# V and the softmax weights of the second column half as float16 parts, a second set of adjacency buffers, and projections between the transposes of x

## The chip, the core and the metric

The kernel runs on one core of a Trainium2 chip. The metric is device microseconds of one execution. Engines are named as in the profile: PE is TensorE, PEld its weight loads, DVE is VectorE, ACT is ScalarE, POOL is GpSimd, SP is SyncE, which here only issues DMAs.

## What is computed

Graph attention with 8 heads of 64 channels over 4096 nodes, a residual and a layer norm:

```python
adj = jnp.maximum(adjacency_matrix, jnp.eye(n))
keys = jnp.einsum('nj,hjk->hnk', x, Wks)        # x is 4096 x 256
queries = jnp.einsum('nj,hjk->hnk', x, Wqs)
values = jnp.einsum('nj,hjk->hnk', x, Wvs)
atts = jnp.einsum('hqk,hmk->hqm', queries, keys) / 8 - 1e16 * (1.0 - adj)
atts = jax.nn.softmax(atts, axis=-1)
y = jnp.einsum('hqm,hmk,hko->qo', atts, values, Wo)
out = _layernorm(x + y)
```

## The kernel before

**Two blocks of code.** `projections` turns x, projects keys, queries and values and writes them to scratch in HBM; `attention` does the rest. Between them every engine meets at a barrier.

**Projections.** x is turned in 8 chunks of 512 rows: PE transposes a chunk (L336), ACT and DVE each copy one half of it out of PSUM (L396, L435). DVE also takes the largest absolute value of each chunk (L432). When all 8 are turned, `scales` on PE (L348 to L356) sums the absolute weights of V, and `scale_weights` on DVE (L453 to L466) divides the V weights by a bound, so that V fits float16. Then come 8 chunks of 12 pieces: 8 tiles of keys and queries (`qk`, two 128x512 float32 matmuls each, L382) and 4 blocks of V (`v`, two such matmuls each, L365), a block of V behind every two tiles. Each tile is split by ACT and DVE into a float32r part and bfloat16 parts (L418, L420, L487) and stored by SP. V is kept as (high, low) pairs. For the chunks 0 to 3 both parts are float16 (`v_f`, 1 MB of stores a chunk). For the chunks 4 to 7 the pair is kept twice, in float32r and in bfloat16 (`v_hl`, `v_bf`, L411, L412, L478, L480), and SP stores 2 MB and 1 MB a chunk. SP issues the adjacency loads of the first row block ahead of the last chunk and those of the second behind it.

**Attention.** There are 64 rounds: 4 pairs of heads times 16 groups of 256 query rows (two row blocks of 128). A round has four rows, u = 0 to 3: head 0 with block 0 and 1, then head 1 with block 0 and 1. A row has 8 steps of 512 key columns, so a round has 32 steps. In each step PE computes scores with one float32r matmul (L856) and two bfloat16 ones (L861) into one of two PSUM tiles, and DVE adds the mask (L1039). ACT takes the exponential.

**The first 2048 columns of a row** (`row_f`) are split into two float16 parts: the high one by ACT (L968), the low one by POOL (`second_part`, L753). SP turns them with DMA transposes (`turn_part`, L659): 4 for each row, part 0 and part 1 times two column pieces, so 16 in a round. PE multiplies them by V in `parts_times_v` (L909) 28 steps and more behind the scores; piece 0 needs the first and the third transpose of a row. DVE may write into `row_f` again when POOL has made the low part of the row two rows before.

**The last 2048 columns** (`row_t`) are turned by PE (L876), and each 128x512 tile is split into a float32r `high` (ACT, L976) and a bfloat16 `low` (DVE, L1059). `high_times_v` (L885) multiplies high by the float32r V, `low_times_v` (L894) low by the bfloat16 V. Both belong to every second step, so to 16 of the 32.

**Masks.** In the rounds 0 to 14 the masks of the next round are made from the adjacency matrix: SP loads 8 parts of 512 KB (`load_adj`, L86) into four `stage` buffers, so that the second row block's part k goes where the first one's part k was; POOL turns each into a bfloat16 mask (`make_part`, L112), clears the diagonal (`finish_mask`) and stores it. From round 15 on the masks are loaded from that scratch (L99). In the last 16 rounds the layer norm is done as well.

**SP's order** is written out in `round_`: q of head 1, the four transposes of row 3 of the round before, two adjacency loads, the four of row 0, two adjacency loads, q of head 0, row 1 with three adjacency loads between, row 2 with one. When the pair of heads changes, k, the cross terms and V of each head (`load_v`, L633 to L635: 1 MB and twice 512 KB) are loaded too.

## Time and profile before

| | us |
|---|---|
| median of 3 runs | 2975.72 (2972.46 to 2978.43) |
| the profiled execution | 2976.14 |
| its span, first to last instruction | 2974.5 |
| PE busy | 2755.2 (93%) |
| ACT busy | 2291.1 (77%) |
| DVE busy | 2228.8 (75%) |
| POOL busy | 1428.9 (48%) |

Times in the rows further down are in microseconds from the start of the span, durations of one instruction in ns. Matmuls are pipelined and the profile models their ends, so starts are compared with starts. "Granted clock" (PEclk) is the clock of PE that the throttle granted, 1.00 for 2.4 GHz and 0.5 for 1.2 GHz. The DMA share is the mean over 16 DMA engines, and can exceed 1 where packets overlap.

### The profile page before, as it was taken

What the parts mean: (1) busy time and instruction counts of PE and PEld (TensorE: products, weight loads), DVE (VectorE), ACT (ScalarE), POOL (GpSimd) and SP (SyncE); (2) the same over time, 40 slices, a digit from 0 to 9 for tenths busy, and PEclk for the clock granted to TensorE, in tenths of its full rate; (3) what the DMA queues carried; (4) which work ended last, traced back from release to release, by engine and by line L of the source; (5) the groups of instructions that cost most, each with busy time, mean ns of one, the idle gap of its engine ahead of it and who ended that gap; (6) DMA issues with size and microseconds to landing.
All of it is one profiled execution on the core that took longest, in us unless ns stands there. A gap on an engine that the chain in (4) does not pass through costs nothing.

```text
span 2974.5 us, 75680 instructions
## 1 busy us (share of the span) xinstructions
PE 2755.2 (93%) x19430; PEld 2112.0 (71%) x19430; DVE 2228.8 (75%) x6364; ACT 2291.1 (77%) x3430; POOL 1428.9 (48%) x946
## 2 busy tenths in 40 slices
PE   7985889898888999999999799999999999999997
PEld 4433667676766777777777677777777777777776
DVE  4444767676777778888888688888887788888886
ACT  2554766676777778888888688888887799888886
POOL 1004666566666344444444344444444355554554
PEclk9997999999999999999999899999999999999999
DMA  4799999999999988888889988888889988888884
GB/s 151 274 355 259 239 228 235 231 244 234 237 243 247 244 185 184 187 184 184 182 180 194 237 179 182 183 175 181 177 181 227 220 170 171 174 181 173 181 171 103
DMA packets 1242314, 607.24 MB, mean 204 GB/s; under 512 B 1106336, under 2 KB 1172896, under 8 KB 1236384
## 3 DMA queue, kind: packets, MB, share of 16 engines
q1 hardware_dynamic: 1226272, 535.49, 82.0%
q0 software_dynamic: 16000, 71.31, 7.5%
q14 instruction: 31, 0.25, 0.0%
q8 instruction: 11, 0.18, 0.0%
HBM read 237.50 MB, written 96.47 MB: 112 GB/s over the span
## 4 chain that ended last, share of the span: by engine, by line
PE 51%; SPq 18%; issue 12%; DVE 4%; DMA 3%; POOL 1%; DVEq 1%; ACT 1%; POOLq 0%; ACTq 0%
SPq L659 13%; PE ps_s L856 11%; PE ps_s L861 10%; PE ps_t L876 10%; PE ps_oy L909 9%; PE ps_oy L885 4%; PE ps_oy L894 4%; PE ps_oy L918 2%; SPq L86 2%; DMA turned<-part 1%; DMA mask<-mask_scr 1%; DMA stage<-in_adj_dram 1%; DVE total L1082 1%; SPq L76 1%; DVE ext L1039 1%
## 5 line engine op out<-in xcount | busy, mean ns | idle before, releaser
L753 POOL TENSOR_TENSOR part<-row_f,part 128x1024 f16<-128x1024 f32 x512 | 1095.5, 2144 | 887.9 <-ACT part L968 886.5
L856 PE MATMUL ps_s<-k_sb,q_sb 128*128 128x512 f32 x2048 | 1012.1, 494 | 131.8 <-DVE ext L1039 76.4
L1039 DVE CUSTOM_DVE_ANT_0 row_t<-ps_s,mask 128x512 f32<-128x512 f32 x1024 | 702.6, 687 | 397.2 <-PE ps_s L861 310.3
L954 ACT ACTIVATE row_f<-row_f,nmax 128x1024 f32<-128x1024 f32 x512 | 588.9, 1150 | 419.0 <-DVE nmax L1051 418.8
L909 PE MATMUL ps_oy<-turned,vf_sb 128*128 128x256 f16 x4096 | 789.8, 275 | 50.6 <-DMA turned<-part 50.5
L1039 DVE CUSTOM_DVE_ANT_0 row_f<-ps_s,mask 128x512 f32<-128x512 f32 x1024 | 683.9, 686 | 197.6 <-PE ps_s L861 92.2
L861 PE MATMUL ps_s<-kx_sb,qx_sb 128*128 128x256 bf16 x4096 | 817.3, 282 | 0.0
L1059 DVE TENSOR_TENSOR low_w<-ps_t,high_w 128x512 bf16<-128x512 f32 x1024 | 702.4, 686 | 6.3 <-ACT high_w L976 6.2
L976 ACT CAST high_w<-ps_t 128x512 fp32r<-128x512 f32 x1024 | 566.6, 575 | 121.2 <-PE ps_t L876 121.0
L876 PE MATMUL ps_t<-ident,row_t 128*128 128x128 f32 x4096 | 625.8, 276 | 1.9 <-ACT row_t L958 1.8
L856 PEld LDWEIGHTS ps_s<-k_sb,q_sb 128*128 128x128 f32 x2048 | 395.2, 193 | 213.8 <-DVE ext L1039 140.7
L968 ACT CAST part<-row_f 128x1024 f16<-128x1024 f32 x512 | 535.6, 1046 | 0.1
L958 ACT ACTIVATE row_t<-row_t,nmax 128x2048 f32<-128x2048 f32 x256 | 513.0, 2004 | 0.0
L876 PEld LDWEIGHTS ps_t<-ident,row_t 128*128 128x128 f32 x4096 | 490.0, 143 | 14.6 <-ACT row_t L958 2.5
L885 PE MATMUL ps_oy<-high_w,v_sb 128*128 128x256 f32 x2048 | 498.7, 325 | 0.5 <-ACT high_w L976 0.4
L861 PEld LDWEIGHTS ps_s<-kx_sb,qx_sb 128*128 128x128 bf16 x4096 | 238.1, 99 | 333.5 <-issue 210.0
L909 PEld LDWEIGHTS ps_oy<-turned,vf_sb 128*128 128x128 f16 x4096 | 402.8, 99 | 94.4 <-issue 56.5
L894 PE MATMUL ps_oy<-low_w,vb_sb 128*128 128x256 bf16 x2048 | 406.3, 280 | 2.9 <-DVE low_w L1059 2.9
L885 PEld LDWEIGHTS ps_oy<-high_w,v_sb 128*128 128x128 f32 x2048 | 313.8, 194 | 13.6 <-ACT high_w L976 1.0
L112 POOL TENSOR_SCALAR mask<-stage 128x1024 bf16<-128x1024 f32 x128 | 133.3, 1043 | 362.4 <-DMA stage<-in_adj_dram 272.1
L1039 DVE DVE_READ_ACCUMULATOR2_ANT ext<- 128x1 f32 x2048 | 170.4, 83 | 0.0
L894 PEld LDWEIGHTS ps_oy<-low_w,vb_sb 128*128 128x128 bf16 x2048 | 119.3, 99 | 49.7 <-DVE low_w L1059 3.7
(77 smaller groups left out, 1439.4 us busy)
## 6 DMA issues: line engine op xcount, KB each, us to landing
mask<-mask_scr SPq DMA_DIRECT2D x192, 512.0 KB, 4.4
stage<-in_adj_dram SPq DMA_DIRECT2D x128, 512.0 KB, 5.6
mask_scr<-mask POOLq DMA_DIRECT2D x32, 1024.0 KB, 5.8
turned<-part SPq DMA_TRANSPOSE x1024, 3.8
y_scr<-total POOLq DMA_DIRECT2D x48, 256.0 KB, 5.9
total<-y_scr POOLq DMA_DIRECT2D x48, 256.0 KB, 4.2
q_scr<-high SPq DMA_DIRECT2D x32, 256.0 KB, 2.3
q_sb<-q_scr SPq DMA_DIRECT2D x128, 64.0 KB, 4.1
```

Of the source, the lines that this page charges most:

```text
L753: nc.gpsimd.tensor_tensor(part[1][u % 2][:, cols], row_f[u % 2][:, cols], part[0][u % 2][:, cols], ALU.subtract).then_inc(second_done, 1)
L856: nc.tensor.matmul(ps_s[s % S_RING][:], q_sb[h][:, b * P:(b + 1) * P], k_sb[:, c * S_W:(c + 1) * S_W], start=True, stop=False)
L861: last = nc.tensor.matmul(ps_s[s % S_RING][:, k * w:(k + 1) * w], qx_sb[h][:, b * P:(b + 1) * P], kx_sb[h][:, c * S_W + k * w:c * S_W + (k ...
L876: last = nc.tensor.transpose(ps_t[t % T_RING][:, k, b * P:(b + 1) * P], row_t[QB * h + b][:, (2 * j + k) * P:(2 * j + k + 1) * P], ident[:])
L885: last = nc.tensor.matmul(ps_oy[h][:, 0, :], v_sb[h][:, 2 * j + k, :], high[t % RING][:, k, :], start=False, stop=False)
L894: last = nc.tensor.matmul(ps_oy[h][:, 0, :], vb_sb[h][:, 2 * j + k, :], low[t % RING][:, k, :], start=False, stop=(j == TILES - 1 and k == 1))
L909: last = nc.tensor.matmul(ps_oy[h][:, 0, :], vf_sb[h][:, n, :], turned[s][h][:, n, :], start=(n == 0 and s == 0), stop=False)
L954: nc.scalar.activation(tile, tile, ACT.Exp, bias=nmax[:, u:u + 1], scale=-1.0, accum_out=sums[:, u, k:k + 1]).then_inc(f_done, 1)
L968: nc.scalar.copy(part[0][u % 2][:, cols], row_f[u % 2][:, cols]).then_inc(first_done, 1)
L976: nc.scalar.copy(high[t % RING][:], ps_t[t % T_RING][:]).then_inc(high_done, 1)
L1039: nc.vector.tensor_tensor_reduce(row[:, at * S_W:(at + 1) * S_W], ps_s[m % S_RING][:], mask[b][:, c * S_W:(c + 1) * S_W], 1.0, 3e38, ALU.a ...
L1059: nc.vector.tensor_tensor(low[t % RING][:], ps_t[t % T_RING][:], high[t % RING][:].bitcast(F32), ALU.subtract).then_inc(low_done, 1)
```

## The change

- V is kept as float16 pairs for all chunks, in one scratch tensor and one buffer `v_sb` for each head (1 MB, one DMA, instead of 2 MB in three). The stores of V in the chunks 4 to 7 are 1 MB each. `high` and `low` of the last 2048 columns are float16.
- There are eight `stage` buffers, four for each row block. SP issues the adjacency loads at other places.
- In chunk 0 the tiles of keys and queries lie between the transposes of x; behind them come `scales` and the four blocks of V. The chunks 1 to 7 keep their order.

```diff
-        self.stage = [sb(f"stage{k}", [P, N // PARTS]) for k in range(PARTS)]
+        self.stage = [[sb(f"stage{b}{k}", [P, N // PARTS]) for k in range(PARTS)] for b in range(QB)]
...
 def load_adj(sp, sh, adj_rows, n, g, b, k):
-    before = PARTS * (QB * n + b - 1) + k + 1
-    if due(before):
-        sp.wait_ge(sh.part_made, before)
+    if due(n):
+        sp.wait_ge(sh.part_made, PARTS * (QB * (n - 1) + b) + (k + 1))
...
-def in_turn(tiles, blocks):
+def in_turn(n, tiles, blocks, chunks):
+    if n == 0:
+        return ([item for t in range(tiles) for item in [("qk", t)] + [("x", t + 1)] * (t + 1 < chunks)]
+                + [("scales", 0)] + [("v", b) for b in range(blocks)])
...
             def chunk(n):
-                for kind, t in in_turn(TILES, CB):
+                for kind, t in in_turn(n, TILES, CB, CHUNKS):
                     if kind == "v":
                         make_v(n, t)
+                    elif kind == "x":
+                        turn_x(t)
+                    elif kind == "scales":
+                        scales()
...
-            for n in range(CHUNKS):
-                turn_x(n)
-            scales()
+            turn_x(0)
...
+                    if kind == "x":
+                        copy_x(t)
+                    if kind == "scales":
+                        weights_without_signs()
+                        spread()
+                        scale_weights()
...
-                            nc.vector.tensor_tensor(v_hl[u][:, :, t, 1, :], heads(ps_v[t % 2]),
-                                                    v_hl[u][:, :, t, 0, :].bitcast(F32), ALU.subtract)
-                            nc.vector.tensor_tensor(v_bf[u][:, :, t, 1, :], heads(ps_v[t % 2]),
-                                                    v_bf[u][:, :, t, 0, :], ALU.subtract).then_inc(v_low, 1)
...
-        high = [sb(f"high_w{s}", [P, 2, G], F32R) for s in range(RING)]
-        low = [sb(f"low_w{s}", [P, 2, G], BF16) for s in range(RING)]
+        high = [sb(f"high_w{s}", [P, 2, G], F16) for s in range(RING)]
+        low = [sb(f"low_w{s}", [P, 2, G], F16) for s in range(RING)]
...
             def load_v(p, h):
-                sp.dma_start(v_sb[h][:].bitcast(F32), scr["v"][2 * p + h]).then_inc(v_in[h], 16)
-                sp.dma_start(vb_sb[h][:], scr["vb"][2 * p + h]).then_inc(v_in[h], 16)
-                sp.dma_start(vf_sb[h][:], scr["vf"][2 * p + h]).then_inc(v_in[h], 16)
+                sp.dma_start(v_sb[h][:], scr["v"][2 * p + h]).then_inc(v_in[h], 16)
...
+                def last_row_loads(n):
+                    if n % 2 == 1:
+                        next_adj(0, n // 2)
+
+                def first_row_loads(n):
+                    if n % 2 == 1:
+                        next_adj(0, 2 + n // 2)
+
                 def second_row_loads(n):
                     if n % 2 == 1:
                         next_mask(0, n // 2)
-                    if n in (0, 2, 3):
-                        next_adj(1, (0, 0, 1, 2)[n])
+                    if n > 0:
+                        next_adj(1, n - 1)
...
-                    turn_row(i - 1, 3)
-                next_adj(0, 0)
-                next_adj(0, 1)
-                turn_row(i, 0)
-                next_adj(0, 2)
-                next_adj(0, 3)
+                    turn_row(i - 1, 3, last_row_loads)
+                else:
+                    next_adj(0, 0)
+                    next_adj(0, 1)
+                turn_row(i, 0, first_row_loads)
...
-                    last = nc.tensor.matmul(ps_oy[h][:, 0, :], v_sb[h][:, 2 * j + k, :], high[t % RING][:, k, :],
+                    last = nc.tensor.matmul(ps_oy[h][:, 0, :], v_sb[h][:, F_BLOCKS + 2 * j + k, :], high[t % RING][:, k, :],
```

**SP, round 1** (the rounds to 14 have the same order). `turned01` and `turned11` with `part01` and `part11` are the high and low parts of row 3 of the round before; `turned00` and `turned10` with `part00` and `part10` those of row 0; x2 are the two column pieces. Before:

```order
L76 DMA qx_sb1<-qx_scr 64x256 x2
L659 DMA_TRANSPOSE turned01<-part01 128x8x128 x2
L659 DMA_TRANSPOSE turned11<-part11 128x8x128 x2
L86 DMA stage0<-in_adj_dram 128x1024
L86 DMA stage1<-in_adj_dram 128x1024
L659 DMA_TRANSPOSE turned00<-part00 128x8x128 x2
L659 DMA_TRANSPOSE turned10<-part10 128x8x128 x2
L86 DMA stage2<-in_adj_dram 128x1024
L86 DMA stage3<-in_adj_dram 128x1024
L74 DMA q_sb0<-q_scr 64x256
```

SP in the same place now, the first digit of a stage buffer being its row block:

```order
L76 DMA qx_sb1<-qx_scr 64x256 x2
L641 DMA_TRANSPOSE turned01<-part01 128x8x128 x2
L85 DMA stage00<-in_adj_dram 128x1024
L641 DMA_TRANSPOSE turned11<-part11 128x8x128 x2
L85 DMA stage01<-in_adj_dram 128x1024
L641 DMA_TRANSPOSE turned00<-part00 128x8x128 x2
L85 DMA stage02<-in_adj_dram 128x1024
L641 DMA_TRANSPOSE turned10<-part10 128x8x128 x2
L85 DMA stage03<-in_adj_dram 128x1024
L74 DMA q_sb0<-q_scr 64x256
```

The first adjacency load moved ahead of the third and fourth transpose of row 3, and the third one ahead of the low parts of row 0.

**PE, the end of the transposes of x**, where `ps_x` and `ps_v` with `xin` are a chunk being turned. Before:

```order
L336 MATMUL ps_v<-ident,xin 128x128 x8
L348 MATMUL ps_x<-w_abs,ones 128x512 x2
L352 MATMUL ps_x<-ones,w_abs 128x2 x16
L356 MATMUL ps_x<-x_diag,ones 128x128
L382 MATMUL ps_p<-xT,wk_sb 128x512 x2
L382 MATMUL ps_p<-xT,wq_sb 128x512 x2
L365 MATMUL ps_v<-wv_sb,xT 128x512 x2
```

PE around the same work now:

```order
L322 MATMUL ps_v<-ident,xin 128x128 x8
L376 MATMUL ps_p<-xT,wq_sb 128x512 x2
L334 MATMUL ps_x<-w_abs,ones 128x512 x2
L338 MATMUL ps_x<-ones,w_abs 128x2 x16
L342 MATMUL ps_x<-x_diag,ones 128x128
L351 MATMUL ps_v<-wv_sb,xT 128x512 x8
```

The two tiles that lay between `scales` and the first block of V are now ahead of `scales`, and the four blocks of V of chunk 0 follow each other.

**DVE at that place.** `w_abs` are the absolute weights that `scales` needs, and `low<-ps_p,high` is the last piece of a tile. Before:

```order
L435 COPY xT<-ps_v 128x512
L441 SCALAR_TENSOR_TENSOR w_abs<-wv_sb 128x16x64 x2
L432 TENSOR_REDUCE x_max<-xin 128x1
L435 COPY xT<-ps_x 128x512
L432 TENSOR_REDUCE x_max<-xin 128x1
```

DVE now:

```order
L423 COPY xT<-ps_v 128x512
L477 SCALAR_TENSOR_TENSOR low<-ps_p,high 128x512
L429 SCALAR_TENSOR_TENSOR w_abs<-wv_sb 128x16x64 x2
L434 TENSOR_REDUCE x_max<-x_max 128x1
L436 TENSOR_SCALAR x_diag<-ident,x_max 128x128
L441 TENSOR_REDUCE x_top<-ps_x 128x1
```

The absolute weights moved from behind chunk 1 to behind the last tile of chunk 0.

## Rows read from the trace of the kernel before

**Rows 1.** The page: chain of work that ended last, shares by line.

```profile
SPq L659 13%; PE ps_s L856 11%; PE ps_s L861 10%; PE ps_t L876 10%; PE ps_oy L909 9%; PE ps_oy L885 4%; PE ps_oy L894 4%; PE ps_oy L918 2%; SPq L86 2%; DMA turned<-part 1%; DMA mask<-mask_scr 1%; DMA stage<-in_adj_dram 1%; DVE total L1082 1%; SPq L76 1%; DVE ext L1039 1%
```

**Rows 2.** Busy time by stretch: stretch, length, engines, granted clock, DMA share, GB/s.

```profile
150.00:200.00 50.00, 50.00 (x118) 22.22 (x117) 26.02 (x39) 31.58 (x59) 0.00 (x0) 1.00 1.03 350
242.70:297.80 55.10, 40.24 (x222) 24.67 (x223) 34.29 (x105) 33.19 (x46) 29.09 (x25) 0.87 1.01 263
297.80:963.20 665.40, 582.94 (x4157) 455.96 (x4156) 465.14 (x1350) 474.35 (x702) 428.83 (x365) 0.94 1.03 238
1094.80:1640.80 546.00, 539.17 (x4110) 430.56 (x4108) 458.99 (x1337) 467.61 (x700) 259.79 (x140) 1.00 0.87 185
1640.80:1740.50 99.70, 87.64 (x629) 69.01 (x629) 69.21 (x200) 67.73 (x101) 37.13 (x22) 0.91 0.93 213
2388.30:2953.60 565.30, 551.12 (x4124) 432.36 (x4124) 465.62 (x1390) 505.85 (x742) 295.07 (x169) 1.00 0.81 171
```

**Rows 3.** Busy time of L1082 alone, four instructions a round.

```profile
297.80:963.20 665.40, 24.26 (x56) 0.94 1.03 238
```

**Rows 4.** PE in a full-speed round, in order of time: start, busy, line, tiles.

```profile
1207.58 0.60 PE L876 MATMUL ps_t<-ident,row_t 128*128 128x128 f32 x4
1208.01 0.38 PE L909 MATMUL ps_oy<-turned,vf_sb 128*128 128x256 f16 x2
1208.15 0.47 PE L856 MATMUL ps_s<-k_sb,q_sb 128*128 128x512 f32 x1
...
1208.70 0.38 PE L909 MATMUL ps_oy<-turned,vf_sb 128*128 128x256 f16 x2
1208.83 0.48 PE L885 MATMUL ps_oy<-high_w,v_sb 128*128 128x256 f32 x2
1209.16 0.39 PE L894 MATMUL ps_oy<-low_w,vb_sb 128*128 128x256 bf16 x2
1209.31 0.48 PE L856 MATMUL ps_s<-k_sb,q_sb 128*128 128x512 f32 x1
```

**Rows 5.** The page: weight loads of L909 and L885, busy and mean ns.

```profile
L909 PEld LDWEIGHTS ps_oy<-turned,vf_sb 128*128 128x128 f16 x4096 | 402.8, 99 | 94.4 <-issue 56.5
...
L885 PEld LDWEIGHTS ps_oy<-high_w,v_sb 128*128 128x128 f32 x2048 | 313.8, 194 | 13.6 <-ACT high_w L976 1.0
```

**Rows 6.** DVE and PE at the start, in order of time.

```profile
12.89 2.36 DVE L441 SCALAR_TENSOR_TENSOR w_abs<-wv_sb 128x1024 f32<-128x1024 f32 x2 [0.67 <-DMA wv_sb<-in_L_gnn_Wvs_dram]
...
42.74 3.62 PE L382 MATMUL ps_p<-xT,wk_sb 128*128 128x512 f32 x4
...
42.98 0.29 DVE L453 TENSOR_REDUCE x_top<-ps_x 128x1 f32<-128x128 f32 x1 [10.76 <-PE ps_x L356]
...
49.51 1.98 PE L365 MATMUL ps_v<-wv_sb,xT 128*128 128x512 f32 x4 [0.94 <-DVE wv_sb L466]
```

**Rows 7.** The end of the projections and the first score, in order of time.

```profile
208.35 0.60 ACT L418 ACTIVATE high<-ps_p 128x512 fp32r<-128x512 f32 x1 [6.40 <-DMA kx_sb<-low]
...
242.79 0.77 PE L856 MATMUL ps_s<-k_sb,q_sb 128*128 128x512 f32 x1 [31.65 <-PEq L154]
```

**Rows 8.** Waits between 297.8 and 963.2: us, times, longest.

```profile
POOL mask L112 <- DMA stage<-in_adj_dram: 63.2, 30, 6.2
DVE row_f L1039 <- POOL part L753: 52.9, 14, 6.7
...
PE ps_s L856 <- DVE ext L1039: 47.2, 14, 6.3
...
PE ps_oy L909 <- DMA turned<-part: 32.8, 20, 3.1
```

**Rows 9.** Waits of SP's queue in the same stretch.

```profile
SPq L654 <- POOL part L753: 2.4, 3, 1.6
```

**Rows 10.** PE in a mask-making round, the wait for the third transpose of row 3.

```profile
637.54 0.45 PE L909 MATMUL ps_oy<-turned,vf_sb 128*128 128x256 f16 x2 [2.10 <-DMA turned<-part]
```

**Rows 11.** DVE behind the reload of V inside 1640.8 to 1740.5.

```profile
1700.85 0.69 DVE L1039 CUSTOM_DVE_ANT_0 row_f<-ps_s,mask 128x512 f32<-128x512 f32 x1 [5.92 <-DMA mask<-mask_scr]
```

96 lines of the change are left out of this document (36 added, 60 removed).

## The prediction, made before the changed kernel had run

> **What bounds the kernel now.** I read the chain of work that ended last first, then busy time by stretch, then the waits of one stretch. The chain [rows 1] names two things: PE's matmuls, and SP's queue at L659, the DMA transposes. The stretches [rows 2] show that these two hold at different times. From 1094.8 to 1640.8 PE is busy for 539.17 of 546.0 us at full clock, while DVE, ACT and the DMA engines (share 0.87) have room: PE bounds it. L1082 runs four times a round and 56 times in such a stretch [rows 3], so the stretch holds 14 rounds of 39.0 us. The stretch from 2388.3 (busy 551.12 of 565.3, 40.4 us a round) is nearly the same, and one like the first lies between them. That makes 42 rounds in which PE's own time counts. From 297.8 to 963.2 masks are made, and 14 rounds take 665.4 us, 47.5 each. There the DMA share is 1.03 and SP waited for other engines for only 2.4 us in total [rows 9]: its queue moves as fast as the DMA engines take the work. PE pays: 47.2 + 32.8 = 80 us of waits, 5.7 a round [rows 8], and a granted clock of 0.94, which costs 0.06 x 665 = 40 us, 2.9 a round. 39.0 + 5.7 + 2.9 is the 47.5.
>
> The sum is made against the profiled execution, 2976.1 us, of which 2974.5 are its span. The median, 2975.7, is the same within 0.4 us, so no correction is made.
>
> **Float16 for the last 2048 columns.** Taken away on PE: the float32r form of two matmuls (L885) in each of 16 steps of a round; nothing is added. Four matmuls of the plain kind start in 1208.01 - 1207.58 = 0.43 us, and a float16 pair ahead of L856 takes 1208.15 - 1208.01 = 0.14 us [rows 4]. The six of L909, L885 and L894 take 1209.31 - 1208.70 = 0.61 us. If all are of the plain kind they take 0.43 + 0.14 = 0.57 us. That saves 0.04 us, 16 times a round: 0.6 us. Over 42 rounds it is **25 us**, all on PE's path. Starts are rounded to 0.01 us, so the bounds are 0.03 and 0.05 us, 20 and 34 us; if in the last 14 rounds something beside PE decides, 17 us. DVE, next in line, is busy for 458.99 of 546.0 us and ACT for 467.61 [rows 2], so neither takes over. The splits keep their sizes and engines; a narrower output leaves ACT's and DVE's passes as they are, since both read float32 from PSUM. I cost them at nothing, and 0.6 us a round more is what they could take before PE's gain is gone.
>
> The weight load of L885 falls from 194 to 99 ns [rows 5], and yet I count nothing for it: L885's two matmuls and the next start fit into 0.33 us, though their two loads sum to 0.39 us, so loads run beside matmuls. The Trainium skill (Perfetto Trace Analysis, Identifying the Most-Contended Engine) says to judge TensorE by the share of its weight loads and not by matmul busy time. By that rule the load is 430.56 of 546.0 us, PE has a fifth of its time free, and what is shortened is the load; that is the third rival below. The starts of rows 4 speak against it here.
>
> **V at half the size.** When the pair of heads changes, V of each head is loaded ahead of a mask, 2 MB before and 1 MB now. DVE waited 5.92 us for that mask [rows 11]. The two rounds took 99.7 us, 21.7 more than two full-speed ones, at clock 0.91 [rows 2]. The DMA engines moved 350 GB/s where they were full, so 1 MB is 3 us. The wait becomes 3 us, and less of the following time is at half clock, for which I take 2 us of the 9 (0.09 x 99.7) lost there. That is 5 us at each of three changes, **15 us** (bounds 9 and 24). The very first V loads shrink from 4 to 2 MB, 6 us of transfer ahead of the first transposes; the first round took 55.1 us, so I take **4 us** (0 to 6).
>
> **Projections.** Before, the last transposes of x ended 10.8 us ahead of the first tile, at 31.9: the bound for the V weights took PE 10.8 us, in which DVE waited [rows 6]. DVE needed 49.5 - 43.0 = 6.5 us more, which two tiles covered (PE idle 0.94). PE ended at 242.79 - 31.65 = 211.1 [rows 7], so the 94 tiles and V blocks from 49.5 on took 1.72 us each. Now eight tiles lie between the transposes. At 1.2 GHz they are 3.4 us each (3.62 us for one with its end [rows 6]), 27 us, at 2.4 GHz 14. Part of this fills waits for x. The eighth ends between 36 and 52; I take 40. But what was hidden is now bare. DVE forms the absolute weights only behind the last tile: the split of that tile costs two ACT passes of 0.60 and a DVE pass of 0.69 [rows 7, 11], the weights 2.4 us [rows 6]; then the bound, 5.4 us at full clock or 10.8 at half (I take 8), then 6.5 us with nothing between. V starts at 40 + 1.9 + 2.4 + 8 + 6.5 = 59, and the 88 pieces left take 151 us, and 2 for a clock that fell while PE waited: PE ends at 212. So this part gains nothing by itself: +1 us.
>
> What follows does gain. The stores of V fall from 3 to 1 MB in four chunks, 8 MB that were moved while the DMA share was 1.03 [rows 2]. ACT's wait of 6.40 us for a stored tile near the end [rows 7] goes nearly, and the adjacency parts land sooner. Of the 31.7 us from PE's last projection to the first score I take 7 off (0 to 10). Together **6 us** less, between 14 less and 10 more.
>
> **Adjacency buffers and order.** The new buffers take away a wait of SP that was never paid: the 2.4 us of rows 9 are all at another line. So only the order counts. What is paid for late parts is a chain: POOL waits for a part (63.2 us), DVE for POOL's low parts (52.9), PE for DVE (47.2, 14 times, once a round) [rows 8]. It is the second block's parts that come last, and their places among the transposes are as before but for the first of them, which now stands one transpose later. The first block's loads move forward by one to two transposes, so a little idle DMA time is filled. Bytes and number of transfers are the same. I take 0.5 us a round, **7 us**. From above: if POOL's wait went wholly, 3.4 us of PE's wait and half the clock loss, 4.9 us a round, 69 us. From below: see the second rival.
>
> **Sum:** 2976 - 25 - 15 - 4 - 6 - 7 = **2919 us**.
>
> **Rivals.** First, the masks are made in time, and PE's wait for DVE once a round goes: up to 62 us more than in my sum, 2857; half of it gives 2888. For it speaks that this wait is in all 14 rounds; against it, that the share of 1.03 leaves little to fill and that the late loads stay where they were.
>
> Second, the slower side. An adjacency load of 512 KB, 1.5 us at 350 GB/s, now stands in SP's queue ahead of the third and fourth transpose of row 3. PE waits for the third already, 2.10 us in one round [rows 10] and 32.8 us in all [rows 8]. If that wait grows by the 1.5 us, is doubled by back-pressure, and brings another 3.4 us at half clock (1.7 us), a round is 4.7 us longer instead of 0.5 shorter: 14 x 5.2 = 73 us above my sum, 2992 us. The kernel is slower than before from (57 - 7) / 14 = 3.6 us a round on. Against it speaks that the round ends on SP's queue, so a wait of PE early in it can be made up. The Trainium skill (DMA: Bandwidth & Descriptors, Queues, rings and completion order) says that each DMA engine takes a queue's descriptors in order; by it the third transpose can't pass the load, which is this rival's first step, and the trace's wait on that transpose agrees with it.
>
> Third, the weight loads of float32r bound PE: 32 a round x 0.095 us x 42 = 128 us instead of 25, 2816 us. The starts speak against it.
>
> Fourth, float16 or the smaller V gives back less than taken, or the projections lose their 10 us: 2945 to 2970.
>
> **How the numbers follow.** My case, 2895 to 2945: 0.58. Masks in time, 2857 to 2895: 0.16. Fourth: 0.12. Within 0.2% (6 us, about what a measurement of this kernel can tell from no change): 0.05. Second, over 2982: 0.06. Third: 0.03. So faster 0.89, same 0.05, slower 0.06. The range 2868 to 2960 leaves out the third and the second, the same, and some of the outer parts of the first and fourth: it holds 0.8.
>
> **What would show it.** In the changed profile: 38.4 us a round where PE is full, with L885 starting at the pace of L909; 47 us a round where masks are made, with PE's wait for DVE still once a round; a wait for the mask of about 3 us behind each reload of V; V's first block at about 59 us and the first score at about 237. The forecast is wrong if mask-making rounds leave 46 to 49 us, if full-speed rounds stay at 39.0, or if the first score comes after 245.

## The result, and the profile after

The changed kernel takes 2960.9 us (median of 20 runs, 2944.0 to 2975.6); the one before took 2972.6 us beside it (20 runs, 2960.4 to 2985.4). The ratio is 0.996, 95% interval 0.9944 to 0.9977. The forecast was 2919, the range 2868 to 2960: the gain is 12 us and not 57, and the time lies 0.9 us above the range.

The profiled execution took 2961.6 us, 14.5 less than that of before. Busy time by stretch of the changed kernel, cut at the same places of the work as [rows 2]: stretch, length, PE, PEld, DVE, ACT, POOL, granted clock, DMA share, GB/s.

```profile
243.50:293.10 49.60, 40.23 (x226) 24.64 (x227) 34.38 (x105) 32.47 (x45) 29.01 (x24) 0.92 0.94 250
293.10:978.00 684.90, 577.51 (x4160) 449.21 (x4159) 466.04 (x1352) 472.76 (x703) 427.91 (x365) 0.94 1.02 231
1101.60:1644.80 543.20, 534.24 (x4114) 424.88 (x4113) 459.39 (x1337) 467.64 (x700) 259.72 (x142) 1.00 0.88 185
1644.80:1735.80 91.00, 83.95 (x626) 65.93 (x624) 69.23 (x200) 67.80 (x101) 37.11 (x22) 0.96 0.92 210
2374.80:2939.30 564.50, 545.07 (x4124) 425.66 (x4124) 465.60 (x1390) 505.75 (x742) 294.70 (x169) 1.00 0.81 171
```

Set against rows 2, stage by stage, with the term of the forecast. A round is counted from one load of `total` by POOL to the next:

| stage | before, us | after, us | change | forecast |
|---|---|---|---|---|
| to the first score | 242.8 | 243.5 | +0.7 | -6 |
| first round | 55.0 | 49.6 | -5.4 | -4 |
| 14 mask-making rounds | 665.4 | 684.9 | +19.5 | -7 |
| three changes of the pair of heads | 332.8 | 310.4 | -22.4 | -15 |
| 42 other rounds | 1657.5 | 1650.8 | -6.7 | -25 |

Three things stand out: the masks, which cost where they were to gain; the rounds bound by PE, with a quarter of their gain; and the projections. The three together are 52 us worse than forecast (26.5, 18.3 and 6.7), and the first round and the changes of the pair 9 us better, which makes the miss of some 42 us.

**The mask-making rounds.** Waits from 293.1 to 978.0 of the changed kernel (us, times, longest), to be read beside [rows 8].

```profile
POOL mask L111 <- DVE ext L1028: 126.4, 19, 13.3
PE ps_oy L898 <- DMA turned<-part: 53.7, 22, 6.1
PE ps_s L845 <- DVE ext L1028: 53.6, 41, 9.3
DVE row_f L1028 <- POOL part L742: 52.6, 15, 9.5
POOL mask L111 <- DMA stage<-in_adj_dram: 51.5, 19, 8.4
```

PE's wait for a transpose rose from 32.8 to 53.7 us, its wait for DVE from 47.2 to 53.6. Most of the first is now on the third transpose of row 3: 44 of the 53.7 us by the head whose matmuls wait, where it was 8.5 of 32.8. POOL waits for its data less than in rows 8 (51.5 after 63.2), but 126.4 us for DVE, which must be through with a mask before POOL may write over it.

**The rounds that PE bounds** went from 39.0 to 38.8 us in 28 of the 42; the last 14, with the layer norm, gained 0.8 us in all (565.3 to 564.5). PE in one of the 28, start, busy, line and tiles, beside [rows 4]; left out are further steps.

```profile
1204.51 0.38 PE L898 MATMUL ps_oy<-turned,v_sb 128*128 128x256 f16 x2
1204.73 0.38 PE L874 MATMUL ps_oy<-high_w,v_sb 128*128 128x256 f16 x2
1204.95 0.38 PE L883 MATMUL ps_oy<-low_w,v_sb 128*128 128x256 f16 x2
1205.08 0.47 PE L845 MATMUL ps_s<-k_sb,q_sb 128*128 128x512 f32 x1
...
1209.31 0.47 PE L845 MATMUL ps_s<-k_sb,q_sb 128*128 128x512 f32 x1
1210.84 0.51 PE L845 MATMUL ps_s<-k_sb,q_sb 128*128 128x512 f32 x1 [0.16 <-DVE ext L1028]
```

The six matmuls take 1205.08 - 1204.51 = 0.57 us, the 0.57 of the forecast, and the weight load of L874 is now 99 ns. But at 1210.84 PE waits for DVE, and that step of the scores lasts 1.53 us. This is DVE just ahead:

```profile
1208.58 0.69 DVE L1048 TENSOR_TENSOR low_w<-ps_t,high_w 128x512 f16<-128x512 f32 x1
1209.25 0.86 DVE L1071 SCALAR_TENSOR_TENSOR total<-ps_oy,rinv,total 128x256 f32<-128x256 f32 x2
1210.10 0.68 DVE L1028 CUSTOM_DVE_ANT_0 row_f<-ps_s,mask 128x512 f32<-128x512 f32 x1
```

Twice a round two accumulations of the output (0.86 us) stand between the passes that PE needs. On average DVE has room, 459.39 of 543.2 us, but not here. The kernel before had the same delay at the same place, a step of 1.48 us:

```profile
1203.13 0.87 DVE L1082 SCALAR_TENSOR_TENSOR total<-ps_oy,rinv,total 128x256 f32<-128x256 f32 x2
1203.24 0.47 PE L856 MATMUL ps_s<-k_sb,q_sb 128*128 128x512 f32 x1
1204.72 0.19 PEld L856 LDWEIGHTS ps_s<-k_sb,q_sb 128*128 128x128 f32 x1 [0.36 <-DVE ext L1039]
```

These are the lengths of single steps, from the start of one score matmul (L856, now L845) to the next, in us, each the median of 13 rounds of the first such stretch. `short_add` is a kernel of the next section in which the burst is cut short.

| step | before | changed | short_add |
|---|---|---|---|
| ordinary, with `high` and `low` | 1.156 | 1.120 | 1.120 |
| ordinary, without | 1.125 | 1.120 | 1.120 |
| the two with the burst | 1.498, 1.486 | 1.542, 1.527 | 1.170, 1.396 |
| one further, 8 steps behind the second | 1.177 | 1.300 | 1.155 |
| the round | 38.98 | 38.73 | 38.08 |

The ordinary steps gained 0.46 us a round, 0.21 of which went again into three steps that wait for DVE.

**The start.** PE around the end of the transposes of x, beside [rows 6], and the first score, beside [rows 7].

```profile
40.89 1.88 PE L376 MATMUL ps_p<-xT,wq_sb 128*128 128x512 f32 x4
47.03 3.75 PE L334 MATMUL ps_x<-w_abs,ones 128*128 128x512 f32 x4 [4.26 <-DVE w_abs L429]
50.58 6.83 PE L338 MATMUL ps_x<-ones,w_abs 128*128 128x2 f32 x32
64.60 2.08 PE L351 MATMUL ps_v<-wv_sb,xT 128*128 128x512 f32 x2 [6.56 <-DVE wv_sb L454]
...
243.52 0.76 PE L845 MATMUL ps_s<-k_sb,q_sb 128*128 128x512 f32 x1 [24.81 <-PEq L155]
```

V starts at 64.6 us, not at 59. The last tile ended near 42.8 and not at 40; PE then waited 4.26 us for the absolute weights, took 11 us for the bound (to 58.03) at half clock, and waited 6.56 us for DVE's scaling. The granted clock (0.88, then 0.50) from two stretches of the changed kernel, 30 to 47 and the bound itself; columns as in the first fence:

```profile
30.00:47.00 17.00, 9.63 (x36) 5.24 (x35) 11.01 (x15) 5.77 (x11) 1.50 (x2) 0.88 0.58 191
47.03:58.03 11.00, 11.00 (x38) 8.65 (x38) 0.24 (x1) 0.00 (x0) 0.00 (x0) 0.50 0.00 0
```

The time from PE's last projection (218.7) to the first score fell from 31.7 to 24.8 us, the 7 us that were forecast.

**Behind the reload of V** inside 1644.8 to 1735.8, beside [rows 11]:

```profile
1696.79 0.69 DVE L1028 CUSTOM_DVE_ANT_0 row_f<-ps_s,mask 128x512 f32<-128x512 f32 x1 [2.94 <-DMA mask<-mask_scr]
```

That is the 3 us forecast; the clock there is 0.96 after 0.91.

### The profile page after: what moved, and what is told of

The parts are those of the page before. It is cut to its first block, busy times and chain, and to the rows that moved or that the text cites. A ratio compares the mean times of both kernels' runs of the same rounds, so it can differ in the third digit from the quotient of the medians.

```text
span 2960.0 us, 75531 instructions
## 1 busy us (share of the span) xinstructions
PE 2719.3 (92%) x19430; PEld 2073.9 (70%) x19430; DVE 2219.5 (75%) x6348; ACT 2281.5 (77%) x3414; POOL 1427.3 (48%) x946
## 4 chain that ended last, share of the span: by engine, by line
PE 58%; SPq 16%; issue 6%; DMA 5%; ACT 4%; DVE 1%; POOL 0%; ACTq 0%; DVEq 0%; POOLq 0%
PE ps_s L845 12%; SPq L641 12%; PE ps_s L850 11%; PE ps_oy L898 11%; PE ps_t L865 10%; PE ps_oy L883 5%; PE ps_oy L874 5%; PE ps_oy L907 3%; DMA turned<-part 3%; SPq L85 2%; ACT row_f L943 1%; DMA mask<-mask_scr 1%; ACT row_t L947 1%; ACT part L957 1%; SPq L76 1%
## 5 line engine op out<-in xcount | busy, mean ns | idle before, releaser
L845 PE MATMUL ps_s<-k_sb,q_sb 128*128 128x512 f32 x2048 | 1005.5, 491 | 125.9 <-DVE ext L1028 88.2
L898 PE MATMUL ps_oy<-turned,v_sb 128*128 128x256 f16 x4096 | 789.0, 275 | 68.7 <-DMA turned<-part 68.7
L1048 DVE TENSOR_TENSOR low_w<-ps_t,high_w 128x512 f16<-128x512 f32 x1024 | 702.3, 686 | 8.8 <-ACT high_w L965 6.2
L965 ACT CAST high_w<-ps_t 128x512 f16<-128x512 f32 x1024 | 565.2, 575 | 130.1 <-PE ps_t L865 129.4
L845 PEld LDWEIGHTS ps_s<-k_sb,q_sb 128*128 128x128 f32 x2048 | 393.8, 192 | 220.1 <-DVE ext L1028 150.2
L898 PEld LDWEIGHTS ps_oy<-turned,v_sb 128*128 128x128 f16 x4096 | 402.5, 99 | 113.4 <-issue 75.5
L883 PE MATMUL ps_oy<-low_w,v_sb 128*128 128x256 f16 x2048 | 395.0, 275 | 3.3 <-DVE low_w L1048 3.3
L874 PE MATMUL ps_oy<-high_w,v_sb 128*128 128x256 f16 x2048 | 395.4, 275 | 0.5 <-ACT high_w L965 0.4
L883 PEld LDWEIGHTS ps_oy<-low_w,v_sb 128*128 128x128 f16 x2048 | 201.8, 99 | 29.4 <-DVE low_w L1048 4.6
L874 PEld LDWEIGHTS ps_oy<-high_w,v_sb 128*128 128x128 f16 x2048 | 202.2, 99 | 26.0 <-ACT high_w L965 1.1
```

The costliest lines, as they stand in the source:

```text
L845: nc.tensor.matmul(ps_s[s % S_RING][:], q_sb[h][:, b * P:(b + 1) * P], k_sb[:, c * S_W:(c + 1) * S_W], start=True, stop=False)
L874: last = nc.tensor.matmul(ps_oy[h][:, 0, :], v_sb[h][:, F_BLOCKS + 2 * j + k, :], high[t % RING][:, k, :], start=False, stop=False)
L883: last = nc.tensor.matmul(ps_oy[h][:, 0, :], v_sb[h][:, F_BLOCKS + 2 * j + k, :], low[t % RING][:, k, :], start=False, stop=(j == TILES - ...
L898: last = nc.tensor.matmul(ps_oy[h][:, 0, :], v_sb[h][:, n, :], turned[s][h][:, n, :], start=(n == 0 and s == 0), stop=False)
L965: nc.scalar.copy(high[t % RING][:], ps_t[t % T_RING][:]).then_inc(high_done, 1)
L1048: nc.vector.tensor_tensor(low[t % RING][:], ps_t[t % T_RING][:], high[t % RING][:], ALU.subtract).then_inc(low_done, 1)
```

## The experiments

Each is measured beside the kernel before on its own chip, where the medians of the latter lay between 2969.7 and 2970.6 us. Ratios are to it, so the changed kernel is 0.996. Edits are shown against the changed kernel unless something else is said.

**First set: which part of the change cost what.** `old_order` puts SP's loads back in the old order. `row3_first` puts back only those of row 3:

```diff
-                    turn_row(i - 1, 3, last_row_loads)
-                else:
-                    next_adj(0, 0)
-                    next_adj(0, 1)
+                    turn_row(i - 1, 3)
+                next_adj(0, 0)
+                next_adj(0, 1)
```

`old_order` has this and besides:

```diff
-                turn_row(i, 0, first_row_loads)
+                turn_row(i, 0)
+                next_adj(0, 2)
+                next_adj(0, 3)
...
-                    if n > 0:
-                        next_adj(1, n - 1)
+                    if n in (0, 2, 3):
+                        next_adj(1, (0, 0, 1, 2)[n])
```

> The changed kernel with SP's order of the adjacency loads as before (two ahead of row 0, two behind it, three in row 1, one in row 2); the eight buffers stay. In the changed kernel's profile the 14 mask-making rounds take 684.9 us, 19.5 more than before. Theory A, the order: the first load now stands ahead of the third transpose of row 3. Then this kernel has about 665 us there and a time of about 2942 us, 0.994 of the changed kernel. Theory B, the order does nothing and the 19.5 us come from chance or from the float16 part: 2961 us, the stretch at 675 to 695 us.

> The changed kernel with one thing undone: the first two adjacency loads stand behind the four transposes of row 3 again. The loads of the other rows stay at their new places. If theory A holds and the third transpose of row 3 is what is late, PE's wait for transposes falls from 55 us over the 14 rounds to about 33, and the time is about 2942 us. If the places in row 0 or row 1 do the harm, it stays at 2961 us. Theory B expects 2961 us.

`f16_only` is the kernel before with one float16 V and float16 `high` and `low`, nothing else: four stage buffers, old order, old projections. Its lines are shown against the kernel before.

```diff
-        high = [sb(f"high_w{s}", [P, 2, G], F32R) for s in range(RING)]
-        low = [sb(f"low_w{s}", [P, 2, G], BF16) for s in range(RING)]
+        high = [sb(f"high_w{s}", [P, 2, G], F16) for s in range(RING)]
+        low = [sb(f"low_w{s}", [P, 2, G], F16) for s in range(RING)]
...
-                sp.dma_start(v_sb[h][:].bitcast(F32), scr["v"][2 * p + h]).then_inc(v_in[h], 16)
-                sp.dma_start(vb_sb[h][:], scr["vb"][2 * p + h]).then_inc(v_in[h], 16)
-                sp.dma_start(vf_sb[h][:], scr["vf"][2 * p + h]).then_inc(v_in[h], 16)
+                sp.dma_start(v_sb[h][:], scr["v"][2 * p + h]).then_inc(v_in[h], 16)
```

> The kernel before with the float16 part alone: V as float16 pairs in one tensor, high and low in float16. Adjacency buffers, SP's order and the projections stay as before. Theory A: full-speed rounds of 38.7 us (against 39.0), changes of the pair of heads 22 us shorter in sum, the first round 5 us shorter, the end of the projections about 8 us earlier, mask-making rounds unchanged: 2973 - 7 - 22 - 5 - 8 = 2931 us, so better than the whole change. Theory B, in which float16 itself lengthens the mask-making rounds: about 2950 us, with 680 us or more for the 14 rounds.

`early_second` leaves row 3 unbroken and asks for the second block's parts earlier: its first behind row 0, the others in row 1, none in row 2. The first block's last two loads also move up, behind the first and the third transpose of row 0, so it moves more than one thing.

> The changed kernel with another order that the eight buffers allow: the first two loads behind row 3, and each of the second block's four loads one transpose earlier than in either kernel. If what PE pays is POOL's wait for the second block's parts (47 us of PE's waits for DVE in the kernel before), the stretch of 14 rounds falls to about 640 us and the time to about 2920 us. If the DMA engines bound these rounds, moving a load helps nothing: 665 us and 2942 us. If a load ahead of a transpose of row 1 does the same harm as in row 3: 680 us, 2960 us.

| kernel | median, us | ratio, 95% interval |
|---|---|---|
| old_order | 2939.4 (6 runs) | 0.9904, 0.9885 to 0.9923 |
| row3_first | 2971.5 (12) | 1.001, 0.9996 to 1.0024 |
| f16_only | 2938.5 (6) | 0.9891, 0.9869 to 0.9914 |
| early_second | 2918.9 (5) | 0.9824, 0.9802 to 0.9845 |

So the order costs about 17 us against the old one (0.996 - 0.9904 of 2970), and the float16 parts alone gain 32. old_order, which has the new projections and the eight buffers besides, is no faster than f16_only (the intervals overlap): these two parts brought nothing. But the obvious culprit did not hold: with row 3 unbroken again the kernel is no faster, it is slower. And early_second, with the second block's parts asked for earlier, comes 20 us below the old order.

**Second set: one move at a time.** I took the load directly ahead of row 1's third transpose for the cause, and tested its place (`a10_back`: row3_first with the row 1 lines of old_order). `early_free` has no load directly ahead of an awaited third transpose of row 1 or 3, and the second block early:

```diff
                 def first_row_loads(n):
-                    if n % 2 == 1:
-                        next_adj(0, 2 + n // 2)
+                    next_adj(n // 2, (2, 3, 0, 1)[n])
...
-                    if n > 0:
-                        next_adj(1, n - 1)
+                    if n > 1:
+                        next_adj(1, n)
...
-                    if n == 0:
-                        next_adj(1, 3)
```

and row 3 as in row3_first.

> The changed kernel with row 3's four transposes unbroken and the second block's loads at the places of before; only the third adjacency load stays where the change put it, ahead of the low parts of row 0. Theory (a load costs when it stands directly ahead of the third transpose of row 1 or row 3): in row3_first the load of the second block's first part, moved directly ahead of the third transpose of row 1, made the 47.2 us of PE's waits at head 0, so here they fall to about 24, the 14 mask-making rounds take about 657 us (687 in row3_first) and the whole 2940. Rival (the third load's place in row 0 is what costs): the rounds stay at 680 to 690 us and the whole at 2970.

> The changed kernel with row 3 unbroken, the first block's two loads behind it, two loads of the first block's rest and the second block's first behind the second, third and fourth transposes of row 0, so that row 1 has loads only behind its third transpose and row 2 none: no load stands directly ahead of a third transpose of row 1 or 3, and the second block's parts are asked for earlier than in early_second. Theory (two prices: a load ahead of such a transpose, and late parts of the second block): PE's wait for DVE stays near the 10.5 us of early_second, the waits on transposes fall below its 57 us, the mask-making rounds take 620 to 633 us, the whole 2905 to 2916. Rival (the DMA engines' work alone sets these rounds, and early_second has already all there is): 635 us or more, 2919 or more. If eight parts issued early crowd out the third transposes of row 1 themselves: waits on transposes over 57 us and more than 640 us.

a10_back: 2948.5 us, 0.9917 (0.9892 to 0.9942), 23 us below row3_first, where about 30 were expected from row 1's place. early_free: 2900.0 us, 0.9756 (0.9727 to 0.9785), better than expected. Its 14 rounds and their waits:

```profile
290.50:919.30 628.80, 563.79 (x4163) 441.83 (x4161) 466.37 (x1354) 473.18 (x706) 428.33 (x365) 0.96 1.05 252
```
```profile
PE ps_oy L890 <- DMA turned<-part: 48.4, 18, 9.3
PE ps_s L837 <- DVE ext L1020: 15.0, 35, 4.6
POOL mask L111 <- DMA stage<-in_adj_dram: 14.2, 7, 4.7
```

PE's wait for DVE, once a round before, is 15.0 us in place of 53.6, and POOL's wait for its data 14.2 in place of 51.5: the chain part, mask, low parts, DVE, PE is nearly gone. But I had credited a10_back's gain to a wait at row 1's third transpose, and that wait stayed: 47.7 us at the head of rows 0 and 1, after 47.2. The gain had come in PE's wait for DVE, 28.8 us after 41.9. So the reading was not yet right, and I made the other moves from old_order, each alone and in pairs. `only_row3` adds the row 3 lines of the change to old_order, `only_row1` its row 1 lines; a10_back is row 0's move alone, `rows_3_1` and `rows_3_0` are pairs, row3_first is rows 0 and 1, the changed kernel all three. `old_again` is old_order once more on the last chip.

> The changed kernel with the old order of loads, except that row 3's transposes have the first load ahead of their third and the second behind their fourth: the change's first move alone. Base: the old order, 656.6 us in the mask-making rounds and 2939 us. Theory (a load directly ahead of the third transpose of row 3 delays PE there, as my second rival said): PE's wait at head 1 rises from 11 to some 40 us, the rounds take 670 to 680 us and the whole 2952 to 2962. Rival (it moves PE's wait from head 0 to head 1, and the sum stays): the wait at head 0 falls by what the one at head 1 gains, 650 to 660 us, the whole 2933 to 2943.

> The changed kernel with the old order of loads, except that the second block's first load stands behind the second transpose of row 1, directly ahead of the third, and not behind the first: the change's third move alone. Theory (this place costs, as putting it back brought 23 us between row3_first and a10_back): PE's wait for DVE rises by about 13 us, time at half clock by 25, the rounds take 675 to 682 us and the whole 2957 to 2965. Rival (it costs only in a queue that row 0's move has broken up already): 655 to 662 us and 2937 to 2945.

> The changed kernel with the loads of row 3 and of row 1 where the change put them and those of row 0 behind row 0 as before. Base 2939 us; row 3's move alone +11, row 1's alone -17. If moves add up: 2933 us and about 650 us of mask-making rounds. If row 1's move costs 23 us as soon as the queue is broken up anywhere ahead of it (as it did with row 0's): 2965 to 2975. Theory from the waits: POOL's last part of a mask decides PE's wait for DVE at the end of a round; in only_row1 POOL waits 50.9 us for the last two parts, in row3_first 78.1. Row 3's move delays the start of the masks, not the last loads, so the first case, 2928 to 2942.

> The changed kernel with the second block's first load back behind the first transpose of row 1, and the loads of rows 3 and 0 where the change put them. If moves add up: 2939 + 11 + 9 = 2959 us, mask-making rounds near 680. If row 1's move is what costs in a queue broken up by row 0's, as between row3_first and a10_back (23 us): some 20 us below the changed kernel, 2938 to 2945. The first is my forecast if the moves' costs are of one kind, the second if row 0's and row 1's form one pair.

> The changed kernel with the old order of loads, once more, on the chip of the two others. 2939 us within 3, with 650 to 660 us of mask-making rounds, if the chip makes no difference; the two others are compared with this run.

Waits are of the 14 mask-making rounds, in us. "Late stores" counts, of the 14 first mask stores of POOL (1 MB each), those that landed over 10 us behind their issue; these and the two parts of a wait by head are worked out from the single instructions in each trace.

| moved | kernel | median | ratio, 95% interval | POOL on DVE | PE on DVE | PE on transposes | late stores |
|---|---|---|---|---|---|---|---|
| none | old_order | 2939.4 | 0.9904, 0.9885 to 0.9923 | 85.6 | 48.0 | 36.4 | 2 |
| none | old_again | 2941.9 | 0.9902, 0.9886 to 0.9919 | 96.4 | 40.7 | 47.0 | 3 |
| 1 | only_row1 | 2922.0 | 0.9844, 0.9823 to 0.9865 | 84.5 | 15.9 | 57.9 | 0 |
| 0 | a10_back | 2948.5 | 0.9917, 0.9892 to 0.9942 | 83.6 | 28.8 | 62.5 | 2 |
| 3 | only_row3 | 2950.1 | 0.9929, 0.9907 to 0.9951 | 121.3 | 70.1 | 40.0 | 5 |
| 0, 1 | row3_first | 2971.5 | 1.001, 0.9996 to 1.0024 | 88.1 | 41.9 | 60.2 | 4 |
| 3, 1 | rows_3_1 | 2958.4 | 0.9957, 0.9941 to 0.9973 | 130.0 | 60.2 | 46.2 | 6 |
| 3, 0 | rows_3_0 | 2958.4 | 0.995, 0.9932 to 0.9967 | 139.6 | 54.5 | 39.0 | 5 |
| all | changed | 2960.9 | 0.996, 0.9944 to 0.9977 | 126.4 | 53.6 | 53.7 | 5 |

Several expectations missed: row 1's move gains 17 us alone and costs 23 on top of row 0's; with row 3's it should have given 2933 by addition and gave 2958. Rows 3 and 0 do add up (2959 by addition, 2958 measured), but the moves as a whole do not: all three would be 2942 and are 2961. But one thing holds in all four kernels with row 3's move, and in none of the others of the table: POOL waits 121 to 140 us for DVE instead of 84 to 96, and 5 or 6 of 14 stores are late instead of 0 to 4. The wait at the third transpose of row 3 is 37 to 44 us in these four (37.4, 39.7, 38.5, 44.2) and 11 to 20 in the others.

Each row of the table is one profiled execution, and not always a typical one: that of only_row3 took 2969.0 us, where its median is 2950.1. And three more kernels with all three moves, described further down, show what in this pattern belongs to the order:

| kernel, all three moves | profiled | 14 rounds | POOL on DVE | third transpose of row 3 | late stores | a round with one, without |
|---|---|---|---|---|---|---|
| changed | 2961.6 | 684.9 | 126.4 | 44.2 | 5 | 52.0, 47.2 |
| covered | 2931.2 | 665.3 | 120.4 | 48.5 | 1 | 50.0, 47.3 |
| plain_proj | 2967.4 | 695.4 | 136.2 | 41.0 | 7 | 51.8, 47.5 |
| short_add | 2924.5 | 674.2 | 129.3 | 41.2 | 3 | 51.2, 47.3 |

POOL's wait for DVE and the wait at row 3's third transpose stay where the order put them. The number of late stores does not: it goes from 1 to 7 with one order, and the 14 rounds go with it. So the late stores follow the length of these rounds from one execution to the next, but that row 3's move brings them is not shown.

The two waits alone are no price either. early_second and paired (below) leave row 3 unbroken and yet have 38.8 and 58.6 us of wait at its third transpose, 121.7 and 144.4 of POOL waiting for DVE, and 4 and 5 late stores, and they are faster than old_order. What they do not have is POOL's wait for its data (14.0 and 1.1 us, where the changed kernel has 51.5) and PE's wait for DVE (10.5 and 5.3).

**What a late store is.** In the changed kernel the nine rounds with an ordinary first store last 47.2 us with 2.3 us of PE waiting for DVE, the five with a late one 52.0 us with 6.5 us. Here are the issues of 5 us around one late and one ordinary store (kind, count, size, us to landing), from 806.4 to 811.4:

```profile
stage<-in_adj_dram SPq DMA_DIRECT2D x2, 512.0 KB, 11.6
mask_scr<-mask POOLq DMA_DIRECT2D x1, 1024.0 KB, 16.1
turned<-part SPq DMA_TRANSPOSE x2, 14.8
```

and from 756.0 to 761.0:

```profile
stage<-in_adj_dram SPq DMA_DIRECT2D x2, 512.0 KB, 6.5
mask_scr<-mask POOLq DMA_DIRECT2D x1, 1024.0 KB, 7.5
turned<-part SPq DMA_TRANSPOSE x2, 6.8
```

Here the loads and transposes of SP's queue that are under way with the late store come late too. What happens in POOL, DVE and PE in that round, 782.2 to 836.4, in order of the engines:

```profile
786.43 0.38 PE L898 MATMUL ps_oy<-turned,v_sb 128*128 128x256 f16 x2 [4.64 <-DMA turned<-part]
832.90 0.79 PE L845 MATMUL ps_s<-k_sb,q_sb 128*128 128x512 f32 x1 [9.29 <-DVE ext L1028]
795.86 1.04 POOL L111 TENSOR_SCALAR mask<-stage 128x1024 bf16<-128x1024 f32 x1 [8.74 <-DVE ext L1028]
824.46 1.04 POOL L111 TENSOR_SCALAR mask<-stage 128x1024 bf16<-128x1024 f32 x1 [8.41 <-DMA stage<-in_adj_dram]
832.15 0.69 DVE L1028 CUSTOM_DVE_ANT_0 row_f<-ps_s,mask 128x512 f32<-128x512 f32 x1 [9.54 <-POOL part L742]
```

PE waits 4.64 us for the third transpose of row 3; POOL gets the mask's buffer only at 795.86 and stores the mask at 807.36, in the midst of row 1's loads; the last part comes at 824.46, 8.41 us late, and DVE and PE wait for it. A late start of the store does not tell the late ones apart: in the changed kernel they are issued 26.0 us into their round on average and the others 24.4, with one of 26.2 and one of 29.4 among the others. In the traces of all kernels but no_adj, 266 first stores, I took what SP had in flight when POOL issued the store. Of the 38 that took 12 us or more, every one met at least one adjacency load and two transposes, 30 of them exactly load, transpose, load, transpose. Such a queue is no sufficient condition: 73 of 114 stores that met it landed within 10 us. What decides between them I don't know, and no run moves the store alone, so the collision is shown as a coincidence in the traces, not by an experiment that takes it away.

**How much the loads cost at all.** `no_adj` leaves out all adjacency loads of the rounds, so that only the eight issued in the projections remain (SP raises the semaphore instead; its expectation names a later start than the edit has); `paired` is early_free with the same loads two by two.

```diff
+    if due(n):
+        sp.sem_inc(sh.adj_in[b][k], 16)
+        return
```

> The changed kernel with the adjacency loads left out from the third round's masks on (POOL turns old data into masks, and PE, DVE and POOL do all their work). It bounds what the loads cost in the mask-making rounds, wherever they stand. Theory (the DMA engines' queue of loads and transposes is the limit there): the 14 rounds come down from 685 us to the 543 us of full-speed rounds plus what POOL's work still costs, 545 to 580, with next to no wait of PE for transposes. Rival (POOL's making of masks, not the transfers, sets the pace): over 620 us, with PE's wait for DVE still once a round.

> early_free with the same loads in pairs: two behind the second and two behind the fourth transpose of row 0, two behind the third of row 1. No transpose that PE waits for has more or fewer loads ahead of it than in early_free, but the loads break the transposes up three times a round instead of six. In the landings of the earlier runs a load behind a transpose lands 2.8 to 3.0 us after it, a load behind a load 1.4 us after. Theory (a lone load between transposes costs about 1.4 us of queue time more than one behind another load): up to 3 x 1.4 = 4 us a round of queue time less; with a part of that on PE's path the mask-making rounds fall from 629 to 590 to 615 us, the whole to 2870 to 2890. Rival (only how many loads stand ahead of a transpose counts): the rounds stay at 622 to 636 and the whole at 2900.

```profile
288.30:855.60 567.30, 544.49 (x4163) 430.26 (x4161) 465.24 (x1354) 469.83 (x704) 427.51 (x365) 1.00 0.80 176
```

Without the loads the 14 rounds of no_adj take 567.3 us (one execution; 2842 us in all), with all of POOL's work: the transfers and not POOL set the pace, and they cost 684.9 - 567.3 = 118 us, the clock's rise from 0.94 to 1.00 included. The DMA share falls to 0.80. paired was a miss: 2931.2 us, 0.9852 (0.9824 to 0.988), slower than early_free by 31 us. PE's wait for DVE is down to 5.3 us there, but it waits 70.7 us for transposes. Of these, 58.6 us are at the third transpose of row 3, after 41.2 in early_free, although no load stands directly ahead of it in either kernel. So of these two orders the one with single loads is better, but why is not shown.

**The rounds that PE bounds.** `short_add` cuts L1071 to 64 of 256 columns.

```diff
-                    last = nc.vector.scalar_tensor_tensor(out=total[:, b, :], in0=ps_oy[h][:, b, :],
+                    last = nc.vector.scalar_tensor_tensor(out=total[:, b, 0:64], in0=ps_oy[h][:, b, 0:64],
```

> The changed kernel with the four accumulations of the output (L1071, 128x256 each, twice a round in a burst of two) on 64 of 256 columns, so three quarters of that sum are left out. Theory (where PE bounds, the float16 gain of 0.6 us a round is 0.24 only because DVE comes late behind this burst twice a round and PE waits 0.17 us each time): the two PE waits go and the 14 full-speed rounds fall from 543.2 to about 538 us (38.4 a round). Rival (the 0.24 us is all that float16 gives, since the pace of the units is set elsewhere): they stay within 1 us of 543.2.

14 such rounds took 535.3 us (first stretch) instead of 543.2, 38.2 each; the whole 2924.5 (one execution). So the burst does hold PE up. But that 38.2 lies near the forecast 38.4 is luck: by the steps above short_add takes away 0.65 us a round, and most of that delay stood in the kernel before too, whose two burst steps of 1.498 and 1.486 us are 0.36 to 0.37 over the others. The kernel before was not run with the shorter burst.

**The projections.** `plain_proj` has the old order (x whole, then scaling, then tiles and V). `covered` keeps tiles between the transposes, makes the absolute weights behind chunk 1 and scales ahead of the last two tiles:

```diff
-        return ([item for t in range(tiles) for item in [("qk", t)] + [("x", t + 1)] * (t + 1 < chunks)]
-                + [("scales", 0)] + [("v", b) for b in range(blocks)])
+        return ([item for t in range(chunks - 2) for item in [("qk", t), ("x", t + 1)]]
+                + [("x", chunks - 1), ("scales", 0)] + [("qk", t) for t in range(chunks - 2, tiles)]
+                + [("v", b) for b in range(blocks)])
```

> The changed kernel with the projections in the old order: x is turned whole, then the V weights are scaled, then tiles and V blocks. Everything behind the barrier is as changed. Theory (the new order lays the scaling of the V weights bare and gives back what it fills, and the early first score of the float16-only kernel came from the old order): V starts at about 47 us, the first score at about 234 instead of 243.5, the whole 10 us less than the changed kernel, near 2951; the mask-making rounds stay at 685. Rival (the earlier first score comes with the old order of loads): the first score stays at 243.

> The changed kernel with the absolute V weights made behind chunk 1's copy, and the scaling of the V weights ahead of the last two tiles of chunk 0, which cover DVE's work on it. Theory (V starts at 64.6 us because this work lies bare): V starts near 52 and the first score comes near 232 to 236 us instead of 243.5, as early as with the old order or earlier. Rival (the waits of PE for x among the tiles, with its clock at half, are the larger part): the first score comes at 239 or later. The mask-making rounds stay at 675 to 695, and the whole comes 5 to 10 us below the changed kernel.

PE in plain_proj, and then in covered: V's first block and the first score.

```profile
48.36 1.98 PE L348 MATMUL ps_v<-wv_sb,xT 128*128 128x512 f32 x4 [1.88 <-DVE wv_sb L454]
...
234.32 0.76 PE L850 MATMUL ps_s<-k_sb,q_sb 128*128 128x512 f32 x1 [24.32 <-PEq L152]
```
```profile
56.81 7.13 PE L352 MATMUL ps_v<-wv_sb,xT 128*128 128x512 f32 x16 [1.98 <-DVE wv_sb L455]
...
232.60 0.77 PE L847 MATMUL ps_s<-k_sb,q_sb 128*128 128x512 f32 x1 [24.45 <-PEq L156]
```

The first score comes 9 and 11 us earlier, as expected. Of the whole less shows: 2958.6 us, 0.9944 (0.9923 to 0.9965), and 2952.5 us, 0.9942 (0.9917 to 0.9968). The intervals overlap that of the changed kernel, so neither is shown to be faster. In plain_proj's trace the mask-making rounds take 695.4 us, with 7 late stores, and in covered's 665.3, with 1: what these rounds vary by from one execution to the next is more than the 9 to 11 us looked for.

**The parts together.** `best` is early_free with the old projections, `best_covered` early_free with those of covered.

> early_free with the projections in the old order: what the two findings give together. If the two are independent, the first score at 234, the mask-making rounds as in early_free, and the whole 10 us less than early_free, 2895 to 2906. If instead a part of the 10 us comes back as later waits in the first rounds, less than 5 us below early_free.

> early_free with the projections of covered: tiles between the transposes of x, absolute weights made early, the scaling ahead of the last two tiles. If the parts add up: first score at 232 to 234 us, mask-making rounds at 610 to 629, the whole 2889 to 2895, level with best (2893). If the earlier first score is given back in later waits, as it was by half in the pairs run so far: 2895 to 2900.

best: 2893.2 us, 0.9745 (0.9714 to 0.9775). best_covered: **2887.8 us, 0.973 (0.9709 to 0.975)**, 83 us below the kernel before and 7 times the gain of the change as made. The two intervals overlap, so best_covered is not shown to be faster than best. Its mask-making rounds:

```profile
280.30:892.30 612.00, 557.08 (x4151) 436.85 (x4149) 463.75 (x1347) 470.95 (x702) 428.30 (x365) 0.97 1.05 258
```
```profile
PE ps_oy L892 <- DMA turned<-part: 43.6, 20, 4.6
PE ps_s L839 <- DVE ext L1022: 10.8, 37, 1.1
POOL mask L111 <- DMA stage<-in_adj_dram: 9.5, 5, 2.5
```

Neither has a late store, and the DMA engines move 258 GB/s where the changed kernel moves 231.

## Why the prediction missed, step by step

**Float16 for the last 2048 columns: mechanism right, size wrong.** The pace was right, 0.57 us for the six matmuls. Forecast 25 us, measured 6.7 in the 42 rounds. Of the 0.6 us a round the ordinary steps gave 0.46, as not every one of them got 0.04 us shorter. The failed step is "DVE, next in line, is busy for 458.99 of 546.0 us ..., so neither takes over": it read the average of a stretch, but around the burst of L1071 DVE already held PE up before the change, and three steps a round took back 0.21 us. The last 14 rounds gave 0.8 us in all, near the nothing of the 17 us bound; PE waits there 10.2 us for DVE, in 41 places. The splits take DVE and ACT no longer than before, as said. Of the third rival (weight loads bound PE, 2816 us) nothing came: the load of L885 halved and the rounds moved by 0.2 us.

**V at half the size: right, under-sized.** The wait behind the reload is 2.94 us, forecast 3. The three changes gave 22.4 us, forecast 15, inside its bounds of 9 and 24; the clock gave back more than the 2 us I took (0.96 of 91.0 us after 0.91 of 99.7: 3.6 us lost where it was 9.0). The first round gave 5.4 for 4.

**Projections: wrong.** Two gains came as forecast: 7 us in the tail, and tiles beside the wait for x. The failed step is the bare piece, "40 + 1.9 + 2.4 + 8 + 6.5 = 59": the last tile was 3 us later, PE stood idle for 4.26 us for the absolute weights, and the bound took 11 us at half clock instead of 8. The 8 was a middle value without a reason: the bound had taken 10.8 us before as well, in which DVE waited [rows 6]. V came at 64.6, PE ended at 218.7 and not at 212, and the part gave +0.7 us for -6. covered brings the first score to 232.6: there PE waits 1.98 us for DVE's scaling, not 6.56, and has no wait for the absolute weights. f16_only, with the old projections, has it at 233.7.

**Adjacency buffers and order: wrong, and in sign.** Forecast -7, measured +19.5 in the profile, about 17 between the medians of old_order and the changed kernel. The failed step is "The first block's loads move forward by one to two transposes, so a little idle DMA time is filled". The runs showed in its place that the new order costs, and that which of its moves costs depends on the others: only_row1 is 17 us below old_order, the same move on top of row 0's costs 23. Why it costs stays open. The sign that the prediction gave itself did not catch it: the mask-making rounds take 48.9 us, inside its 46 to 49.

The second rival had the first link: PE's wait on row 3's third transpose rose, from 8.5 to 44 us. None of the 97 transposes that SP issued directly behind an adjacency load in those rounds landed before it, while each of the 14 small loads of q issued directly behind such a load did. The Trainium skill (DMA: Bandwidth & Descriptors, Queues, rings and completion order) says that a DMA engine takes a queue's descriptors in order, and also that DMAs of one queue need not complete in the order of their issue. The trace agrees with both, the first by those 97 and the second by the 14; "can't pass the load" in the prediction holds for the transposes of this trace. But the rival priced it as time that PE loses there. It loses some; my reading is that the price comes a link later, where DVE releases the mask later and POOL begins and stores it later. In the table of moves the waits fit that, but early_second has the same waits and is faster, so the reading is not shown. "A wait of PE early in it can be made up", my argument against that rival, left POOL out. The other argument, that the second block's late parts are what is paid for, is borne out by early_second and early_free, in which POOL's wait for its data falls to 14 us, though both move loads of the first block too; the first rival, 2857 to 2888 us, is what best_covered came near with another order.

The fourth rival, 2945 to 2970 us, had the time, with a chance of 0.12, and two of its causes: float16 gave less, and the projections lost. It did not have the largest, the order. What failed in the range is that it left little room for several terms to miss together.
